# Building an edge slot table with indirect scatters to DRAM in place of one-hot matmuls

**Profile.** How to read it: one execution, slowest core, us unless ns; L and a number is a source line. 1 busy time by engine, 2 the same in 40 slices (tenths; PEclk the granted TensorE clock), 3 DMA queues, 4 the chain that set the end, 5 groups by cost and what they waited for, 6 DMA issues and landing times. The chain is left out here.

```text
span 2565.2 us, 33125 instructions
## 1 busy us (share of the span) xinstructions
PE 2442.1 (95%) x13860; PEld 1955.0 (76%) x13860; DVE 1036.9 (40%) x2063; ACT 675.4 (26%) x873; POOL 577.2 (22%) x488
## 2 busy tenths in 40 slices
PE   7999999999999999999999999969966899899998
PEld 5877777777777777888888777747755777687776
DVE  6364433433301102344445556524442763443223
ACT  2211111111112111244434334346522121222111
POOL 0000000000077740222223433314411621000001
PEclk9999999999999999999999999989997999899999
DMA  8322222222222224476677877654639433422202
GB/s 236 101 77 74 77 75 94 92 74 78 77 79 81 78 85 135 146 221 205 210 220 237 259 245 222 205 153 128 163 92 236 126 113 96 113 86 77 77 5 72
DMA packets 172491, 334.90 MB, mean 131 GB/s; under 512 B 62048, under 2 KB 99057, under 8 KB 167858
## 3 DMA queue, kind: packets, MB, share of 16 engines
q1 hardware_dynamic: 134096, 216.58, 28.8%
q0 software_dynamic: 38112, 115.90, 14.8%
q10 hardware_dynamic: 130, 0.27, 0.0%
HBM read 239.98 MB, written 92.69 MB: 130 GB/s over the span
## 5 line engine op out<-in xcount | busy, mean ns | idle before, releaser
L42 PE MATMUL p_ring<-p_whi,p_xT_hi 128*125 128x512 f32 x1760 | 703.6, 400 | 6.2 <-DVE p_wlo L400 5.2
L43 PE MATMUL p_ring<-p_wlo,p_xT_hi 128*125 128x512 f32 x1760 | 694.0, 394 | 0.0
L44 PE MATMUL p_ring<-p_whi,p_xT_lo 128*125 128x512 f32 x1760 | 693.5, 394 | 0.0
L42 PEld LDWEIGHTS p_ring<-p_whi,p_xT_hi 128*125 128x125 f32 x1760 | 326.5, 186 | 84.8 <-issue 3.9
L44 PEld LDWEIGHTS p_ring<-p_whi,p_xT_lo 128*125 128x125 f32 x1760 | 326.9, 186 | 83.2
L43 PEld LDWEIGHTS p_ring<-p_wlo,p_xT_hi 128*125 128x125 f32 x1760 | 326.7, 186 | 77.3
L444 POOL DMA_INDIRECT p_grow<-mid_y,slot_row x180 | 218.2, 1212 | 516.9 <-PE p_ps_t L775 463.2
L400 DVE TENSOR_TENSOR p_wlo<-p_raw,p_whi 128x1024 fp32r<-128x1024 f32 x104 | 127.0, 1223 | 498.5 <-ACT p_whi L396 498.5
L481 ACT ACTIVATE p_stage<-p_ring 125x512 f32<-125x512 f32 x160 | 95.6, 597 | 762.6 <-PE p_ring L44 762.6
L652 DVE SCALAR_TENSOR_TENSOR p_glo<-p_grow,slot_rc,p_ghi 128x1024 fp32r<-128x1024 f32 x180 | 230.3, 1280 | 127.3 <-ACT p_ghi L491 126.7
L491 ACT ACTIVATE p_ghi<-p_grow,slot_rc 128x1024 fp32r<-128x1024 f32 x180 | 200.9, 1145 | 267.8 <-PE p_ps_t L775 171.9
(11 more groups left out here) (196 smaller groups left out, 3023.6 us busy)
## 6 DMA issues: line engine op xcount, KB each, us to landing
p_raw<-in_w SPq DMA_DIRECT2D x25, 2048.0 KB, 9.7
mid_y<-p_stage SPq DMA_DIRECT2D x160, 240.0 KB
raw<-in_w SPq DMA_DIRECT2D x10, 2048.0 KB, 9.5
mid_tm<-p_stage SPq DMA_DIRECT2D x60, 240.0 KB
a_qk<-mid_qkT SPq DMA_DIRECT2D x20, 512.0 KB, 5.5
a_v<-mid_tm SPq DMA_DIRECT2D x160, 64.0 KB
mid_qkT<-p_stage SPq DMA_DIRECT2D x64, 125.0 KB
mid_attnT<-a_att SPq DMA_DIRECT2D x10, 512.0 KB, 3.5
```

The costliest lines, as they stand in the source:

```text
L42: nc.tensor.matmul(out, a[0], b[0], start=first, stop=False)
L43: nc.tensor.matmul(out, a[0], b[1], start=False, stop=False)
L44: return nc.tensor.matmul(out, a[1], b[0], start=False, stop=last)
```

**Starting point.**

- median of 3 runs: 2571.47 us (2563.96 to 2572.7)
- profiled execution, own time: 2566.95 us
- its span: 2565.2 us
- TensorE busy: 2442.1 us (95%)
- VectorE busy: 1036.9 us (40%)
- ScalarE busy: 675.4 us (26%)
- GpSimd busy: 577.2 us (22%)
- mean granted TensorE clock: 0.981 of full speed

**Computes.**

```python
N, D, R = 1250, 1024, 8                 # 21250 edges (src, dst, type)
out = x @ root + bias
for r in range(R):
    mask = (edge_type == r)
    sums = segment_sum(x[src] * mask[:, None], dst, N)
    cnt = segment_sum(mask, dst, N)
    out = out + (sums / maximum(cnt, 1.0)[:, None]) @ weight[r]
```

**Modification.** The slot table of source rows, keys and targets is no longer made of matmuls. After slot_of_rank, VectorE makes for every edge a record of four words (row of mid_y, key of the count, target, 0) and its place in a DRAM table; edges without a slot in this round get a spare place behind the table. GpSimd first stores an empty table, then writes the records with 180 indirect scatters of 125 records each, waits for them all, and loads the table with one DMA. VectorE copies the three columns out of it. The 90 groups of one-hots and products now hold the counts alone.

```diff
@@ gpsimd, ahead of its wait for rc_ready
+            pool.wait_ge(table_made, EMPTY_MADE)
+            pool.dma_start(table_mid[0:SLOTS, :].rearrange("(p c) e -> p c e", p=P), table_empty[:, :, :]
+                           ).then_inc(table_moved, 16)
+            pool.iota(spare[:, :], [[1, EJ]], base=SLOTS, channel_multiplier=EJ,
+                      allow_small_or_imprecise_dtypes=True).then_inc(spare_ready, 1)
+            pool.wait_ge(table_moved, EMPTY_STORED)
+            pool.wait_ge(table_made, ENTRIES_MADE)
+            for j in range(EJ):
+                pool.indirect_dma_start(out=table_mid, out_offset=bass.IndirectOffsetOnAxis(place[:, j:j + 1], 0),
+                                        in_=entry[:, j, :], in_offset=None).then_inc(table_moved, 16)
+            pool.wait_ge(table_moved, SCATTERED)
+            pool.dma_start(table_in[:, :, :], table_mid[0:SLOTS, :].rearrange("(p c) e -> p c e", p=P)
+                           ).then_inc(table_moved, 16)
@@ vector, ahead of the edge sort
+            ch.link(dve.memset(table_empty[:, :, :], 0))
+            dve.memset(table_empty[:, :, 2:3].bitcast(F32), -1.0).then_inc(table_made, 1)
@@ vector, after slot_of_rank
+            row, target = entry[:, :, 0:1], entry[:, :, 2:3].bitcast(F32)
+            flat, column = inside[:, :], tmp[:, :]
+            ch.link(dve.tensor_scalar(flat, hi[:, :], float(NC), None, ALU.is_lt))
+            ch.link(dve.scalar_tensor_tensor(flat, rank[:, :], float(CAP * P), flat, ALU.is_lt, ALU.mult))
+            ch.link(dve.scalar_tensor_tensor(column, lo[:, :], float(NC), hi[:, :], ALU.mult, ALU.add))
+            dve.wait_ge(spare_ready, 1)
+            ch.link(dve.tensor_tensor(column, column, spare[:, :], ALU.subtract))
+            ch.link(dve.tensor_tensor(column, column, flat, ALU.mult))
+            ch.link(dve.tensor_tensor(place[:, :], column, spare[:, :], ALU.add))
+            ch.link(dve.tensor_tensor(column, code[:, :], dl[:, :], ALU.subtract))
+            ch.link(dve.tensor_scalar(column, column, 1.0, 0.0, ALU.subtract, ALU.max))
+            ch.add(dve.scalar_tensor_tensor(row, column.unsqueeze(2), N / P, srcf[:, :].unsqueeze(2), ALU.mult, ALU.add))
+            ch.add(dve.tensor_copy(target, dl[:, :].unsqueeze(2)))
+            ch.add(dve.tensor_scalar(entry[:, :, 3:4], dl[:, :].unsqueeze(2), 0.0, None, ALU.mult))
+            ch.link(dve.tensor_scalar(flat, bkt[:, :], 0.0, None, ALU.max))
+            dve.scalar_tensor_tensor(entry[:, :, 1:2], dl[:, :].unsqueeze(2), float(NB), flat.unsqueeze(2),
+                                     ALU.mult, ALU.add).then_inc(ch.sem, 1)
+            ch.n += 1
+            ch.wait()
+            dve.sem_inc(table_made, 1)
@@ vector, the 90 groups and the step behind them
-                        o = one_hots(dve, k, job[v % 2][:, jj, :], slice(JU * v + jj, JU * v + jj + 1))
+                        o = count_hots(dve, k, job[v % 2][:, jj, :], slice(JU * v + jj, JU * v + jj + 1))
...
-                    read_table(dve, ch, k, ps_src, ps_dst, typ, wcol).then_inc(slots_ready, 1)
+                    dve.wait_ge(table_moved, TABLE_LANDED)
+                    dve.tensor_copy(k["slot_row"][:, :], table_in[:, :, 0:1].rearrange("p c e -> p (c e)"))
+                    dve.tensor_copy(k["slot_key"][:, :], table_in[:, :, 1:2].rearrange("p c e -> p (c e)"))
+                    dve.tensor_copy(k["slot_dst"][:, :], table_in[:, :, 2:3].bitcast(F32).rearrange("p c e -> p (c e)")
+                                    ).then_inc(slots_ready, 1)
@@ tensor, the 90 groups
-                        o = table_products(nc, job[v % 2][:, jj, :], ps_src, ps_dst, ps_cnt)
+                        o = count_products(nc, job[v % 2][:, jj, :], ps_cnt)
@@ helpers
+def count_hots(dve, k, out, j):
+    i16 = k["iota16"]
+    dve.tensor_scalar(out[:, 436:436 + TT], i16[0:EP, 0:TT], k["dl"][:, j], None, ALU.is_equal)
+    return dve.tensor_scalar(out[:, 562:562 + NB], i16[0:EP, 0:NB], k["bkt"][:, j], None, ALU.is_equal)
+def count_products(nc, j, ps_cnt):
+    return nc.tensor.matmul(ps_cnt[0:TT, 0:NB], j[:, 436:436 + TT], j[:, 562:562 + NB], start=False, stop=False)
```

More of the change, by code:

```diff
@@ L206, in phase_project @@
     assert mem.cursor <= after_sort
+    SLOTS, EDGES = P * NC, EP * EJ
+    at = 2 * half
+    entry = mem.at("p_entry", [EP, EJ, 4], U32, at)
+    place = mem.at("p_place", [EP, EJ], U32, at + 16 * EJ)
+    spare = mem.at("p_spare", [EP, EJ], F32, at + 20 * EJ + 16)
+    inside = mem.at("p_inside", [EP, EJ], F32, at + 24 * EJ + 32)
+    table_in = mem.at("p_table_in", [P, NC, 4], U32, at + 28 * EJ + 48)
+    table_empty = mem.at("p_table_empty", [P, NC, 4], U32, at + 28 * EJ + 48 + 16 * NC)
     tmp, mv, rstd = keep["hi"], keep["mv"], keep["rstd"]
     k = keep
+    table_mid = io["table"]
     y_mid, u_mid, rc_mid = io["y"], io["u"], io["rc"]
@@ L243, in phase_project @@
         rc_landed = sem("rc_landed")
+        table_made, table_moved, spare_ready = sem("table_made"), sem("table_moved"), sem("spare_ready")
+        EMPTY_MADE, ENTRIES_MADE = 1, 2
+        EMPTY_STORED, SCATTERED, TABLE_LANDED = 16, 16 + 16 * EJ, 32 + 16 * EJ
         g_landed = [sem(f"g_landed{s}") for s in range(NRAW)]
@@ L805, in _ @@
                     pe.wait_ge(base_read, 1)
-                    for o_, n_ in tables:
+                    for o_, n_ in tables[2:]:
                         table(o_, zero16[:, 0:n_], zero16[:, 0:o_.shape[1]], start=True)
@@ L830, in _ @@
                             pe.wait_ge(ov["ready"], EJ * rd + JU * j + (jj + 1))
-                            table_products(nc, job[jj][:, 0, :], ps_src, ps_dst, None).then_inc(ov["used"], 1)
+                            table_products(nc, job[jj][:, 0, :], ps_src, ps_dst).then_inc(ov["used"], 1)
                     for o_, n_ in tables[:2]:
@@ L1661, in one_hots, with table_products @@
     i16 = k["iota16"]
-    col = {n: k[n][:, j] for n in ("lo", "hi", "srcf", "code", "dl", "bkt")}
+    col = {n: k[n][:, j] for n in ("lo", "hi", "srcf", "code")}
     dve.tensor_scalar(out[:, 0:128], i16[0:EP, 0:128], col["lo"], col["srcf"], ALU.is_equal, ALU.mult)
     dve.tensor_scalar(out[:, 128:256], i16[0:EP, 0:128], col["lo"], col["code"], ALU.is_equal, ALU.mult)
-    dve.tensor_scalar(out[:, 436:436 + TT], i16[0:EP, 0:TT], col["dl"], None, ALU.is_equal)
-    dve.tensor_scalar(out[:, 562:562 + NB], i16[0:EP, 0:NB], col["bkt"], None, ALU.is_equal)
     return dve.tensor_scalar(out[:, 256:256 + NC], i16[0:EP, 0:NC], col["hi"], None, ALU.is_equal)
-def table_products(nc, j, ps_src, ps_dst, ps_cnt):
+def count_hots(dve, k, out, j):
[4 more added lines that the diff above has]
+    return nc.tensor.matmul(ps_cnt[0:TT, 0:NB], j[:, 436:436 + TT], j[:, 562:562 + NB], start=False, stop=False)
+def table_products(nc, j, ps_src, ps_dst):
     hi = j[:, 256:256 + NC]
     nc.tensor.matmul(ps_src[0:P, 0:NC], j[:, 0:128], hi, start=False, stop=False)
[L1674 to L1677, removed]
+    return nc.tensor.matmul(ps_dst[0:P, 0:NC], j[:, 128:256], hi, start=False, stop=False)
 SLOT_STEPS, TABLE_STEPS = CAP + 1, 12
@@ L1731, in build @@
             io[name] = nc.dram_tensor("mid_" + name, shape, F32, kind=MID).ap()
+        io["table"] = nc.dram_tensor("mid_table", (P * NC + EP * EJ, 4), U32, kind=MID).ap()
         keep["gate_landed"] = [ctx.enter_context(nc.semaphore(f"gate_landed{h}")) for h in range(2)]
```

**Effect.** Faster: a run takes 0.87% less time than it did.

| | before | after |
|---|---|---|
| median | 2570.86 us (2563.96 to 2572.7) | 2546.76 us (2544.99 to 2549.5) |
| ratio | | 0.9913, 95% interval 0.9899 to 0.9927 |
| span of the profiled execution | 2565.2 us | 2547.8 us |

The kernel became faster by 0.9%, 24 us by the medians (18.8 to 26 us by the interval). Their ratios are to these times, and against 2567.96 us the changed kernel's median is 21.2 us lower.

A forecast was written before the change was run, and what follows sets the result against it. The prediction took TensorE to bound the kernel where the change acts. Removed products -29.5 us, remaining count products +4.5 us and the record chain +4 us gave -21 us, 2550 us, range 2540 to 2566 us.

The forecast's parts named there:

- What a removed product is worth: In the table product groups on TensorE: 360 matmuls go, 0.082 us each by distances between starts, saving 29.5 us.
- What the remaining count products cost: In each group, the second count product's weight load is only partly hidden: 0.05 us, 4.5 us in all; worst 18 us.
- The record chain ahead of the first group: Between slot_of_rank and the first group: about fourteen linked VectorE operations and two fills, less three one-hots, add about 4 us once.
- The scatters: On GpSimd from 163 us: 180 at 1.3 us each, done near 400 us; table wanted near 680 us, nothing waits.
- how a late table would hurt: At 4 us per scatter, table near 885 us, VectorE then TensorE stop, some 155 us lost, about 2705 us; slower 0.10.
- The sum: For the whole kernel: -29.5 + 4.5 + 4 = -21 us, giving 2550 us; faster by over 0.5% had 0.67.

**Why the prediction was right.**

The cause of the outcome is TensorE's time. TensorE is never idle in the stretch from 161 to 674 us, and four of the six small matmuls of each of 90 groups are gone there. With VectorE's three one-hots for them put back and used by nothing, the changed kernel took 2547.13 us, its old time within the spread; with these 360 matmuls put back as well, 2575.82 us: 28.7 us. From that goes what the longer wait at the first group and the slow clock behind it cost, some 6 to 7.5 us. Measured for the whole change are 24 us, 2570.86 to 2546.76 us.

- **What a removed product is worth.** The forecast took it from the distance between starts, 0.082 us, not from the listed duration of 0.24 us: 29.5 us. By durations it would have been 88 us. The runs give 0.080 us for each, with the loss of the next point already taken off. Right.
- **What the remaining count products cost.** The forecast took off 4.5 us for weight loads that 0.03 us matmuls no longer hide, at worst 18 us. The two now take 0.09 us together, where 0.06 us was their share before, although each weight load is listed with 0.137 us. That is a loss of about 0.03 us for each group, 2 to 3 us. The Trainium skill says on its page "TensorE: Matmul & The Clock Gate", section "Back-to-back issue gap", that the spacing in a stream of loads and matmuls is set by both operations, pipelined. The trace agrees in so far as the load is mostly hidden: 0.045 us for each product on average, beside loads of 0.137 us.
- **The record chain ahead of the first group.** The forecast had 4 us, once. The wait is 3.69 us instead of 0.38, near what was forecast, but the term was too small: behind it 12 matmuls ran at a granted clock of 0.50, 0.43 us apart instead of 0.23, which is 2.4 us more. With the first one-hots made ahead of the chain, wait and slow stretch were both gone and the kernel took 2539.27 us, 7.5 us less. So this step of the sum, the price of a late VectorE, was mis-sized: about 6 us by the trace and 7.5 us by the medians, where 4 us were taken. The forecast had looked at the wait and not at the clock behind it. The same page of the Trainium skill, section "What's actually happening", has the throttled state as the default that activity releases; the trace agrees, with 1.00 before the wait and 0.50 after it.
- **The scatters.** Forecast: 1.3 us each, done near 400 us. They took 1.59 us from one to the next and ended near 447 us, and it did not matter, since the table is read at 675 us. Without them the kernel took 2545.8 us. With twice as many, the last one issued near 732 us, VectorE stood for 64.4 us, TensorE for 22.8 us, and the kernel took 2569.19 us. The forecast's picture of how a late table would hurt (VectorE stops ahead of its weight splits, TensorE some 45 us later) is borne out: TensorE went on for 44 us after VectorE had stopped (673.8 to 717.4 us).
- **The sum.** Forecast -21 us and 2550 us; measured -24 us and 2546.76 us. The gain ahead of the stall, 28.7 us, was put at 25 us (29.5 less 4.5), and the stall of 6 to 7.5 us at 4 us. The two errors go opposite ways, so that the sum came out this near is in part luck.

A little stays open. Of the 7.5 us the trace names 5.7 us (3.3 of wait, 2.4 of slow clock); the rest is inside the spread of the runs. And 28.7 less 7.5 us are 21.2 us, where 24 were measured. The later timing of the kernel before, 2567.96 us, gives 21.2 us, so the difference may be no more than the spread of that kernel's times.

**What to carry to other kernels.**

In a stretch where TensorE is never idle, a small matmul is worth the distance to the next start, not its listed duration: here 0.08 us and not 0.24. Work that moves to idle engines is free for as long as its slack lasts, so put a number on the slack (here about 223 us) and on what the consumer has buffered (45 us). And when a chain of small VectorE operations is added ahead of something that TensorE wants, see whether it can stand behind it: the four one-hots of the first group, made early, brought 7.5 us, nearly a third of what the whole change did.

**What the runs showed of the hardware.**

- A single wait of 3.7 us took TensorE's granted clock from 1.00 to 0.50 and cost 2.4 us more behind it, 1.6 us in the run without scatters, where the slow stretch ended sooner; the wait of 0.38 us at the same place before left it at full speed (granted clock 1.00, 0.23 us between starts).
- A scatter of 125 records of 16 bytes held GpSimd for 1.19 us in the median, with 0.36 us between two in the mean, against 0.94 us for a gather of 4-byte words; the last one had landed 2.1 us after its issue ended.
- While the scatters ran, 36 of VectorE's 360 one-hots took over 0.35 us, up to 0.65 us instead of 0.24 to 0.26; all 36 stood before 429 us, and there was none without the scatters. The Trainium skill has, on the page "SBUF — State Buffer", section "SBUF: two separate sides", a port pair that VectorE and GpSimd share and that one of them holds alone; no run here shows which port was held, only that the stretching comes and goes with the scatters. It cost the kernel nothing.
